# Down projection of a transformer layer: intermediate rows rounded through 32-bit integers on DVE and ACT, without POOL

## The edit

DVE multiplies every row and writes the product as 32-bit integers into a tile that lies over the same memory (`hfi`, `hxi`), which rounds it. ACT copies the integers to bf16 and then issues the load that refills the slot. POOL does nothing in this stage. The slots become eight: four more (`hx`) lie where `xqt0` lies, so they are loaded only after the last gate and up unit that reads `xqt0`, and the last 16 rows, some of which are written to `xqt0`, use the first four slots only.

```diff
+        hx = sb(era_h, "hx", [128, 4 * NTOK], F32)
+        era_h.close()
+        hxi = sb(era_h, "hxi", [128, 4 * NTOK], I32)
+        era_h.close()
         xqt0 = sb(st, "xqt0", [128, KCH * 512], BF16)
...
         hf = sb(era_h, "hf", [128, 4 * NTOK], F32)
+        era_h.close()
+        hfi = sb(era_h, "hfi", [128, 4 * NTOK], I32)
...
                 if u == 124:
                     SE.wait_ge(s_u, 120)
                     for ic in range(4):
+                        load_h(ic)
+                if u == 127:
+                    SE.wait_ge(s_u, 124)
+                    for ic in range(4, 8):
                         load_h(ic)
...
+        h_slot = [ic % 8 if ic < 48 else ic % 4 for ic in range(64)]
+        def h_row(ic, tiles):
+            k = h_slot[ic]
+            return tiles[k // 4][:, (k % 4) * NTOK:(k % 4 + 1) * NTOK]
+        def h_fill(ic):
+            return h_slot[:ic + 1].count(h_slot[ic])
...
-            if ic >= 4:
-                SE.wait_ge(s_hq, ic - 3)
-            SE.dma_start(out=hf[:, (ic % 4) * NTOK:(ic % 4 + 1) * NTOK],
-                         in_=d_h[ic]).then_inc(h_in[ic % 4], 16)
+            if ic >= 8:
+                SE.wait_ge(s_hq, max(x for x in range(ic) if h_slot[x] == h_slot[ic]) + 1)
+            SE.dma_start(out=h_row(ic, (hf, hx)), in_=d_h[ic]).then_inc(h_in[h_slot[ic]], 16)
...
             for n in range(ND - 5):
                 if n >= 1:
                     first(at_d[n + 5])
-                if n < 15:
-                    for ic in range(4 * n + 4, 4 * n + 8):
-                        load_h(ic)
+                if n < 16:
+                    for ic in range(4 * n, 4 * n + 4):
+                        SE.wait_ge(s_pg, ic + 1)
+                        SE.copy(hq_block(ic), h_row(ic, (hfi, hxi))).then_inc(s_hq, 1)
+                        if ic < 44:
+                            load_h(ic + 8)
+                        elif 48 <= ic < 60:
+                            load_h(ic + 4)
...
             def quantise(ic):
-                h = hf[:, (ic % 4) * NTOK:(ic % 4 + 1) * NTOK]
-                if ic % 2 == 1:
-                    VE.wait_ge(s_pg, ic // 2 + 1)
-                else:
-                    VE.wait_ge(h_in[ic % 4], 16 * (ic // 4 + 1))
-                    VE.tensor_tensor(h, h, rrb[:, :], op=OP.mult)
-                    VE.drain()
-                VE.tensor_scalar(hq_block(ic), h, MAGIC, MAGIC, op0=OP.add,
-                                 op1=OP.subtract).then_inc(s_hq, 1)
+                VE.wait_ge(h_in[h_slot[ic]], 16 * h_fill(ic))
+                VE.tensor_tensor(h_row(ic, (hfi, hxi)), h_row(ic, (hf, hx)), rrb[:, :],
+                                 op=OP.mult).then_inc(s_pg, 1)
...
-        def gpsimd_down():
-            GP.wait_ge(s_rb, 2)
-            for ic in range(1, 64, 2):
-                h = hf[:, (ic % 4) * NTOK:(ic % 4 + 1) * NTOK]
-                GP.wait_ge(h_in[ic % 4], 16 * (ic // 4 + 1))
-                GP.tensor_tensor(h, h, rrb[:, :], op=OP.mult).then_inc(s_pg, 1)
```

More of the change, by code:

```diff
@@ L861, in stage_f @@
         sg3 = sb(st, "sg3", [128, 2 * 2048], BF16)
+        era_h = ExitStack()
+        hx = sb(era_h, "hx", [128, 4 * NTOK], F32)
+        era_h.close()
+        hxi = sb(era_h, "hxi", [128, 4 * NTOK], I32)
+        era_h.close()
         xqt0 = sb(st, "xqt0", [128, KCH * 512], BF16)
@@ L890, in stage_f @@
         hq_b = sb(era_d, "hq_b", [128, 2 * NTOK], BF16)
-        era_h = ExitStack()
         hf = sb(era_h, "hf", [128, 4 * NTOK], F32)
+        era_h.close()
+        hfi = sb(era_h, "hfi", [128, 4 * NTOK], I32)
         era_h.close()
@@ L916, in stage_f @@
         s_ht, s_fin, s_rt, s_rb = sem("f_ht"), sem("d_fin"), sem("d_rt"), sem("d_rb")
-        h_in = [sem(f"dh_in{i}") for i in range(4)]
+        h_in = [sem(f"dh_in{i}") for i in range(8)]
         s_pg, s_hq, s_mm, s_o = sem("d_pg"), sem("d_hq"), sem("d_mm"), sem("d_o")
@@ L1344, in rows_cols @@
             return slice(t * 128, (t + 1) * 128), slice(ob * 512, (ob + 1) * 512)
+        h_slot = [ic % 8 if ic < 48 else ic % 4 for ic in range(64)]
[4 more added lines that the diff above has]
+            return h_slot[:ic + 1].count(h_slot[ic])
         def load_h(ic):
-            if ic == 0:
+            if ic in (0, 4):
                 for i in range(3):
                     SE.wait_ge(st_h[i], 48)
-            if ic == 4:
+            if ic == 8:
                 for i in range(3):
                     SE.wait_ge(st_h[i], 16 * ((NU - i + 2) // 3))
-            if ic >= 4:
-                SE.wait_ge(s_hq, ic - 3)
-            SE.dma_start(out=hf[:, (ic % 4) * NTOK:(ic % 4 + 1) * NTOK],
-                         in_=d_h[ic]).then_inc(h_in[ic % 4], 16)
+            if ic >= 8:
+                SE.wait_ge(s_hq, max(x for x in range(ic) if h_slot[x] == h_slot[ic]) + 1)
+            SE.dma_start(out=h_row(ic, (hf, hx)), in_=d_h[ic]).then_inc(h_in[h_slot[ic]], 16)
         def sync_down():
@@ L1475, in stage_f @@
         vector_down()
-        gpsimd_down()
         barrier()
```

## The program it belongs to

```python
def _quant_weight(w):
    scale = jnp.mean(jnp.abs(w)) + EPS
    return (jnp.clip(jnp.round(w / scale), -1.0, 1.0), scale)
def _quant_act(x):
    s = jnp.max(jnp.abs(x), axis=-1, keepdims=True) / 127.0 + EPS
    return (jnp.clip(jnp.round(x / s), -128.0, 127.0), s)
def _qlinear(x, w):
    wq, ws = _quant_weight(w)
    xq, xs = _quant_act(x)
    return jnp.einsum('bsi,oi->bso', xq, wq) * xs * ws
gate = jax.nn.silu(_qlinear(x, w_gate))      # I = 8192, H = 2048
up = _qlinear(x, w_up)
return _qlinear(gate * up, w_down)
```

## Baseline

| | before |
|---|---|
| time, median of 3 runs | 4043.82 us (4029.96 to 4588.89) |
| profiled execution: its own time / span of the slowest core | 4026.49 us / 4024.8 us |
| busy: PE, DVE, ACT, POOL | 3756.4, 2398.2, 1870.7, 323.8 us |
| first pass of the down projection, first to last group's first matmul | 3512.5 to about 3683 us |
| one sign of a weight block on ACT (L1109), mean | 1992 ns |
| one second step of a weight block on DVE (L1180), mean | 2349 ns |

### One profiled run, no edit

The page is one execution under the profiler, slowest core; times in us unless marked ns, Lnnn a source line. Parts: engine busy times, 40 slices in busy tenths (PEclk is TensorE's granted clock), DMA queues, the critical chain, the costliest instruction groups (busy, mean ns, idle before and its releaser), DMA issues.

```text
span 4024.8 us, 55661 instructions; the slowest of 8 cores (4005.4 to 4024.8 us)
## 1 busy us (share of the span) xinstructions
PE 3756.4 (93%) x18538; PEld 1851.7 (46%) x18538; DVE 2398.2 (60%) x3304; ACT 1870.7 (46%) x2812; POOL 323.8 (8%) x140
## 2 busy tenths in 40 slices
PE   5989999999779999999998699999999999878999
PEld 2434444444335555555555244444444444323444
DVE  6554334442068888888886247646666666597432
ACT  2332334333248888878888124244444444312221
POOL 1110121211000000000000000000000000153000
PEclk9999999999989999999999899999999999889999
DMA  7574687886554353443332656435556565577553
GB/s 220 179 245 141 212 272 233 261 260 200 175 187 132 114 173 114 131 153 125 123 121 85 213 191 206 167 114 193 188 192 192 189 193 187 185 272 253 182 192 126
DMA packets 238599, 733.67 MB, mean 182 GB/s; under 512 B 86000, under 2 KB 119024, under 8 KB 177392
## 3 DMA queue, kind: packets, MB, share of 16 engines
q1 hardware_dynamic: 208368, 545.56, 42.5%
q10 hardware_dynamic: 29952, 184.56, 13.4%
HBM read 646.15 MB, written 83.89 MB: 181 GB/s over the span
## 4 chain that ended last, share of the span: by engine, by line
PE 81%; DVE 5%; ACT 4%; issue 3%; DMA 3%; DVEq 2%; SPq 1%; ACTq 0%; POOL 0%; POOLq 0%
PE fb L1069 22%; PE fb L1411 6%; PE tp L633 6%; PE pb L309 5%; PE pb L310 5%; PE pb L311 5%; PE pb L314 3%; PE pb L316 3%; PE pb L315 3%; PE fb L1026 3%; PE fb L1027 2%; PE fb L1029 2%; PE sp L621 2%; PE sp L623 2%; PE sp L622 2%
## 5 line engine op out<-in xcount | busy, mean ns | idle before, releaser
L1109 ACT ACTIVATE sg<-wf,wsml 128x2048 bf16<-128x2048 f32 x192 | 382.4, 1992 | 377.3 <-DVE wd L1180 163.1
L693 DVE TENSOR_TENSOR ptl<-tp,pth 128x512 bf16<-128x512 f32 x576 | 396.8, 689 | 180.1 <-ACT pth L749 175.4
L1069 PE MATMUL fb<-xqt,wgq 128*128 128x512 bf16 x2048 | 464.9, 380 | 0.4 <-ACT xqt L1124 0.4
L1069 PE MATMUL fb<-xqt,wuq 128*128 128x512 bf16 x2048 | 462.9, 379 | 0.0
L741 ACT ACTIVATE s_ring<-s_ring,nb 128x512 f32<-128x512 f32 x576 | 418.0, 726 | 32.0 <-ACT ab L106 29.3
L749 ACT CAST pth<-tp 128x512 bf16<-128x512 f32 x576 | 334.0, 580 | 147.7 <-PE tp L633 144.7
L633 PE MATMUL tp<-identf_s,s_ring 128*128 128x128 f32 x2304 | 351.3, 275 | 46.1 <-DVE ptl L693 45.4
L633 PEld LDWEIGHTS tp<-identf_s,s_ring 128*128 128x128 f32 x2304 | 279.5, 141 | 187.8 <-issue 103.4
L687 DVE TENSOR_SCALAR_CACHE_REDUCE s_ring<-sp,cm 128x512 f32<-128x512 f32 x448 | 332.1, 744 | 7.0 <-PE sp L623 4.6
L1069 PEld LDWEIGHTS fb<-xqt,wgq 128*128 128x128 bf16 x2048 | 200.9, 98 | 243.2 <-issue 3.3
L1069 PEld LDWEIGHTS fb<-xqt,wuq 128*128 128x128 bf16 x2048 | 200.3, 98 | 241.7
(11 more groups left out here) (170 smaller groups left out, 6870.8 us busy)
## 6 DMA issues: line engine op xcount, KB each, us to landing
wf<-wg ACTq DMA_DIRECT2D x64, 1024.0 KB, 7.5
wf<-wg SPq DMA_DIRECT2D x64, 1024.0 KB, 6.6
wf<-wu SPq DMA_DIRECT2D x64, 1024.0 KB, 6.5
wf<-wd_blocks SPq DMA_DIRECT2D x64, 1024.0 KB, 6.3
ab<-wu ACTq DMA_DIRECT2D x48, 1024.0 KB, 5.0
av<-wd_blocks SPq DMA_DIRECT2D x96, 512.0 KB, 4.0
xt<-x_cols SPq DMA_DIRECT2D x38, 1024.0 KB, 9.5
wf<-wq SPq DMA_DIRECT2D x32, 1024.0 KB, 6.5
```

The source lines that it names most:

```text
L693: VE.tensor_tensor(pt[1][:, c], tp[e % 2][:, :], pt[0][:, c], op=OP.subtract).then_inc(a_lo, 1)
L1069: t = TE.matmul(out, w[:, k * 512 + it * 128:k * 512 + (it + 1) * 128], xt[:, k * 512:(k + 1) * 512], start=(k == 0), stop=(k == KCH - 1))
L1109: SE.activation(sg3[:, (e % 2) * 2048:(e % 2 + 1) * 2048], slot_ap(m), AF.Sign, bias=half, scale=1.0).then_inc(it_act, 1)
```

## A guess before measuring

The pace at which rows reach TensorE was taken as the bound, afterwards the transfers. 29 us from the pace, some 3 us at the start and a few from early loads made 33 us off 4,036: 4,003 us, range 3,982 to 4,024.

## On the chip

New time over old: 0.9889, so faster.

| | after |
|---|---|
| three runs | 3991.63, 3992.42, 3992.61 us |
| ratio to the kernel before | 0.9889, 95% interval 0.9849 to 0.993 |
| profiled execution: its own time / span of the slowest core | 3991.63 us / 3990.0 us |
| busy: PE, DVE, ACT, POOL | 3723.4, 2328.1, 1936.6, 230.7 us |
| first pass, first to last group's first matmul | 3509.6 to 3646.7 us |

The median over all runs, 4187.11 us, mixes in executions in which a die ran at a lower clock, as it also did in runs of the kernel before; the times and ratios in this document leave them out. The ratio is taken against the two runs before, 4029.96 and 4043.82 us. Five later runs of the kernel before, beside the experiments, took 4028.86 to 4032.37 us; against these the change gave about 38 us, some 1%.

The account below looks back on a forecast made before the run.

Parts of the forecast that it names:

- at most 67 us could be won there: First pass of the down projection, steps between first and last group: 15 x (11.35 - 6.9) = 67 us, 1.7%, at most.
- POOL's products stretched DVE's: First pass: the same DVE product takes 1.21 us at its shortest and up to 3.38 us while POOL works.
- the pace afterwards: First pass, per group of four rows: transfers 9.4 us, ACT 8.7, DVE 7.5; so 11.35 falls to about 9.4 us.
- the rows loaded ahead: First pass: eight rows loaded ahead were to give a few us more.
- the mis-sized term: Gain in the first pass: 15 x 1.95 = 29 us from the faster groups, a few us more from early loads.
- The last 16 rows: End of the first pass: these rows have four slots again and were to gain little.
- The start: Start of the first pass: the first group was to start some 3 us earlier.
- The strongest way to the other side: ACT in the first pass: an integer copy of 2.0 us makes a group 12.5 us and the time 4,050 us.
- the starting value of 4,036 us: Whole kernel before the change: undisturbed runs of about 4,036 us, from which the gain of 33 us was taken.

## Afterwards

### Why the prediction was right in its mechanism and mis-sized one term

**Main cause of the outcome.** Before the change DVE set the pace of the down projection's first pass, and POOL, multiplying every second row beside it, made DVE's own instructions longer. A product that takes DVE 1.22 us alone took 2.02 us on the mean and up to 3.38 us; a rounding took 0.69 us alone and 1.36 us on the mean over 32 of the 64 rows. Moving POOL's products to DVE and changing nothing else shortened the pass (first matmul of the first group of four rows to first matmul of the last, median of eight cores) from 171.0 to 148.6 us and the kernel to 0.9931 of before, about 28 of the 38 us that the whole change gave. DVE had waited only 2.3 us for POOL's results, so it is not waiting that fell away. Putting POOL products that nothing uses beside the changed kernel lengthened the pass again from 136.1 to 150.8 us. The second run shows the contention itself, since in it nobody waits for POOL's results before the last rows.

The Trainium skill, "SBUF — State Buffer", section "Who interferes with whom", states that DVE and GpSimd share a pair of SBUF ports, and that a DVE instruction with two SBUF inputs, or one in a mode that uses both ports, and a GpSimd instruction that reads SBUF block each other until the first is done. The trace agrees for the product and for the weight step (two large inputs each; the step went from 2.35 to 3.53 us on the mean beside POOL's added products). It agrees in form too: before the change 20 of DVE's 32 products took 1.21 to 1.23 us, the other 12 took 3.25 to 3.38 us, and none lay between, as when an instruction waits for another and then runs at full speed. The rounding has one large input and was held up as well (0.68 to 0.70 or 2.3 to 2.8 us, nothing between); that it runs in the mode with both ports fits its 0.69 us for as many elements as the product does in 1.22 us, but no run here shows it.

**Where the rest came from.** Rounding on ACT and the eight slots gave the rest only together. Eight slots added to the old kernel left its time at 1.0 of before (0.9984 to 1.0016), because DVE stayed busy 43.5 to 44.0 of 45 us. The new kernel with four slots had a pass of 147.1 us, 1.5 us less than the old kernel without POOL, because DVE then waited 26.6 us for loads. Both together took the pass from 148.6 to 136.1 us. Eight slots with the rounding still on DVE and POOL idle were not run.

**Point by point.**

- That rows, not TensorE, set the pace of this pass, that at most 67 us could be won there, and that all later passes stay: right. The pass lost 34.9 us, and the groups after it run as before.
- That POOL's products stretched DVE's: right, and shown by two runs.
- The step that failed is the pace afterwards. The transfers, at 333 GB/s, were to be the bound of every group at 9.4 us, with ACT just behind at 8.7 us and the rows loaded ahead worth about one microsecond in the sum. Measured: 136.1 / 15 = 9.1 us on the mean, but 8.6 us in the first nine steps from group to group, 9.4 us in the next two and 9.65 us in the last four (medians of the cores). In the first eleven steps the transfers were full, at 322 to 339 GB/s, yet in the first nine DVE waited at most 2.7 us in all for loads, on any core: the rows loaded ahead made up for what the transfers lacked, and ACT, with 8.1 us a group when it doesn't wait, set the pace. In the last six steps DVE waited 8 to 14 us.
- So the mis-sized term is the gain in the pass: 29 us for the pace and one for the rows loaded ahead, against 34.9 us measured. Four more rows in SBUF at the start are 2.1 MB that the pass needn't carry, 6.3 us at the predicted 333 GB/s; this estimate would account for the missing 5 us. The changed kernel with four slots lost 11.0 us, which holds both this and the deeper queue; how much each gives stays open.
- Neither bound is far from the other. Halving ACT's copies gave nothing (a pass of 137.7 us): DVE then waited 6 to 12 us for loads in the first nine steps already. Taking most of the weight transfers away gave 4.3 us.
- The last 16 rows, with four slots, were to gain little. They gained 1.8 us a group (11.45 to 9.65 us), not much less than the mean of 2.3 us.
- The start was to come 3 us earlier: from the end of the factors' copy to the first matmul it was 9.7 us before and 7.6 us after, so 2.1 us.
- The strongest way to the other side, an integer copy of 2.0 us on ACT, did not come: the copy took 1.04 us. (The terms of that case add up to 12.3 us a group, not 12.5.)
- The time was put at 4,003 us; the runs took 3,992 us, inside the stated range, and the ratio is 0.9889 (0.9849 to 0.993). The forecast gain was 33 us, the measured about 38 us. The other 6 us come from the starting value of 4,036 us, the mean of two runs of which one, 4043.82 us, lay above all five later ones.

### What to carry to other kernels

When two engines share a job and the bound one shows instructions far above their shortest time, work out that engine's load at the shortest time with all of the job on it: here DVE alone (10.0 us a group) beat DVE with POOL's help (11.4 us). Deeper buffers are worth little while another engine is full; try them again once it is relieved: here they took 3 us off the pass before and 11 us after. When the new bound and the next one lie close together, as ACT's 8.1 us and the transfers' 9.4 us a group here, relieving either gives little. And work out how long the data loaded ahead lasts: here it hid full transfers for nine of fifteen steps.

### What the runs showed of the hardware that was not expected

- The stretch fell on the one-input rounding even more than on the product: over all 64 rows the roundings cost 79.3 us beside POOL and 44.5 us without it, 35 us; the 32 products 25.6 us more than 1.218 us each. An instruction was held up wholly or not at all: nearly all of those held up lost 2.0 to 2.2 us, where POOL's shortest product takes 2.34 us.
- Thirty POOL products of 2.74 us each cost DVE about 44 us, 1.5 us for each one. Here a held-up product took 2.9 us and a held-up weight step mostly 3.98 us, so 1.6 to 1.7 us more than alone.
- In the 9 us around the start of the pass (3,503 to 3,512 us) the core moved 381 GB/s at a DMA share of 1.00; over stretches of 30 to 35 us a share of 0.96 to 1.00 meant 322 to 344 GB/s. The Trainium skill, "DMA: Bandwidth & Descriptors", section "Specifications", gives about 358 GB/s as a core's limit from HBM; the longer stretches agree with it, the short one lies above.
